# First attention by pairs of heads, and a shorter first round of row maxima

### Which function is being tuned?

```python
x = x + jnp.tanh(g_xattn[0]) * cross_attention_0(layernorm(x), ctx)   # 16 heads of 16, alibi bias
x = x + jnp.tanh(g_ffn[0]) * mx_quantised_linear(layernorm(x))
x = x + jnp.tanh(g_xattn[1]) * cross_attention_1(layernorm(x), ctx)   # 16 heads of 64
x = x + jnp.tanh(g_ffn[1]) * mixture_of_8_experts_top_2(layernorm(x))

# the attention that the change touches
scores = jnp.einsum('bhqd,bhkd->bhqk', q, k) * scale + bias[None]
attn = jax.nn.softmax(scores, axis=-1)
out = jnp.einsum('bhqk,bhkd->bhqd', attn, v)
```

### What was edited?

In iterations 0 to 2 of the first attention a unit is now (pair, tile): all 13 tiles of one pair, then all 13 of the other. The products are still issued for two units at a time; these are now two tiles of one pair. The last iteration keeps its order. The prologue takes only the 8 chunks of the first pair, so that its chunks 4 to 7 need the second half of the keys; the second pair's 8 chunks are spread over the first units of iteration 0. Each pair's maxima are negated, turned and copied by themselves at units 10 and 22 (seven turns in place of four), the projection of query pair 3 moves from the prologue to unit 1, and the value projections of tiles 10 to 12 stand behind the first turn.

```diff
...
 LAG = 2
+FIRST0 = 8
+TURNS0 = {(0, 10): 1, (0, 22): 2, (1, 10): 3, (1, 22): 4, (2, 10): 5, (2, 22): 6}
 WIDE0 = 32
...
-    def __init__(self, n, heads, scale, chunks, turn_at, den_at, out_at, group):
+    def __init__(self, n, heads, scale, chunks, turn_at, den_at, out_at, group, begun=0):
         self.n = n
...
-        self.plan, done = {}, 0
+        self.plan, done = {}, begun - self.chunks if begun else 0
         for s, count in enumerate(chunks):
...
         n, u = divmod(s, self.units)
-        t, j = divmod(u, self.heads // 2)
+        if self.n == 0 and not self.paired(n):
+            j, t = divmod(u, KT)
+        else:
+            t, j = divmod(u, self.heads // 2)
         return n, u, t, j
...
 def program(nc, a, out):
-    maxima = [0, 2, 0, 1, 1, 1, 0, 1, 0, 1, 1, 1, 1, 1, 1, 0, 1, 1, 0, 1, 1, 0, 1, 1, 1, 1]
-    maxima += [1, 0, 1, 1, 0, 1, 0, 0, 1, 0, 1, 0, 0, 0, 0, 1, 1, 1, 1, 1, 1, 0, 1, 1, 1, 0]
-    maxima += [2, 0, 1, 1, 0, 1, 1, 0, 1, 0, 1, 0, 0, 1, 0, 1, 1, 0, 1, 1, 0, 0, 0, 0, 0, 0]
-    L0 = Layer(0, 4, D0 ** -0.5 / KSCALE, maxima, 22, 4, 12, 2)
+    maxima = [1, 1, 1, 1, 1, 1, 0, 1, 1, 0, 1, 1, 1, 1, 1, 1, 1, 1, 1, 0, 1, 0, 2, 0, 1, 1]
+    maxima += [1, 1, 1, 0, 1, 1, 0, 0, 1, 0, 1, 1, 2, 1, 1, 0, 1, 1, 1, 1, 1, 0, 2, 0, 1, 1]
+    maxima += [1, 0, 1, 1, 0, 1, 0, 0, 1, 0, 1, 0, 2, 1, 0, 1, 1, 0, 1, 1, 0, 0, 0, 0, 0, 0]
+    L0 = Layer(0, 4, D0 ** -0.5 / KSCALE, maxima, 22, 4, 13, 2, FIRST0)
     L1 = Layer(1, 2, D1 ** -0.5, 7 * [2, 2, 1, 1, 1, 1, 1, 2, 2, 2, 1, 0, 0], 11, 3, 8, 1)
...
             if l == 0 and n == 0:
-                part, pair, i, qt = c // 8, c // 4 % 2, c // 2 % 2, c % 2
+                pair, part, i, qt = c // 8, c // 4 % 2, c // 2 % 2, c % 2
                 return 2 * pair + i, qt, part
...
         K0BANK = [BANK[b] for b in (0, 1, 2, 3, 4, 5, 6, 2)]
-        q0_bank = lambda p: BANK[{1: 3, 3: 5}.get(p, 7)]
+        q0_bank = lambda p: BANK[{1: 3}.get(p, 7)]
         v0_bank = lambda t: BANK[3 + (t + 1) % 3]
         K0_PARTS = (range(0, 4), range(4, 6), range(6, 2 * NCH))
-        BETWEEN = [("v", 0), ("v", 1), ("v", 2), ("v", 3), ("v", 4), ("v", 5), ("v", 6), ("v", 7), ("v", 8),
-                   ("v", 9), ("v", 10), ("v", 11)]
-        Q0_SLOTS = {(0, 2): 4, (0, 10): 5, (1, 14): 6, (1, 17): 7}
+        BEHIND = 10
+        Q0_SLOTS = {(0, 1): 3, (0, 4): 4, (0, 14): 5, (1, 15): 6, (1, 18): 7}
...
-            for p in range(2, PAIRS - 2):
+            for p in range(2, 5):
                 queries0_rest(p)
-            for v, k in ((0, 0), (0, 1), (1, 0)):
+            split_w1(0, 0)
+            queries0_rest(5)
+            for v, k in ((0, 1), (1, 0)):
                 split_w1(v, k)
...
-                act.wait_ge(m_turned[l], n + 1)
+                act.wait_ge(m_turned[l], (min(2 * n + i, 6) if l == 0 else n) + 1)
                 if l == 0:
...
                 L = LS[l]
-                for i in range(2):
+                for i in range(2 if l else 0):
                     max_row(l, 0, i)
...
                             take_output(l, n - 1)
-                        if l == 0 and 0 < u - L.turn_at <= 2 and n + 1 < L.iters:
-                            max_row(l, n + 1, u - L.turn_at - 1)
+                        if l == 0 and (n, u - 1) in TURNS0:
+                            max_row(0, *divmod(TURNS0[n, u - 1], 2))
+                        if l == 0 and (n, u - 2) == max(TURNS0):
+                            max_row(0, L.iters - 1, 1)
                         for j in range(2):
...
             nc.scalar.activation(GATE[:, :], GRAW, ACT.Tanh).then_inc(gates, 1)
-            for kind, i in BETWEEN:
-                if kind == "v":
-                    take_values0(i)
-                else:
-                    for j in range(2):
-                        queries0_full(i, j)
-            for j in range(2):
-                queries0_full(3, j)
-            take_values0(KT - 1)
+            for t in range(BEHIND):
+                take_values0(t)
+            max_row(0, 0, 0)
+            for t in range(BEHIND, KT):
+                take_values0(t)
             attention(0)
...
                 dve.wait_ge(mx_scored[l], L.chunks * n + c + 1)
-                if l == 0 and c == 0 and n:
-
-                    dve.wait_ge(m_neg[l], n)
+                if l == 0 and c in (0, 8) and n:
+
+                    dve.wait_ge(m_neg[l], 2 * n - 1 + c // 8)
                 bank = MBANK[l][c % len(MBANK[l])]
...
-            def negate_max(l, n):
-                L = LS[l]
-                dve.wait_ge(mx_reduced[l], L.chunks * (n + 1))
-                if n:
-
-                    dve.wait_ge(m_turned[l], n)
+            def negate_max(l, e):
+
+                if l == 0:
+                    dve.wait_ge(mx_reduced[0], 8 * (e + 1) if e < 6 else L0.chunks * L0.iters)
+                else:
+                    dve.wait_ge(mx_reduced[1], L1.chunks * (e + 1))
+                if e:
+
+                    dve.wait_ge(m_turned[l], e)
                 else:
                     dve.wait_ge(consts, 2)
-                if l == 0:
+                if l == 0 and e < 6:
+                    h = e % 2
+                    cols = MS[:, :, :, 32 * h].rearrange("p j i -> p (j i)")
+                    maxima = MX[:, 2 * h:2 * h + 2, :, 0:NCH // 2].rearrange("p j i c -> p (j i) c")
+                elif l == 0:
                     cols = MS[:, :, :, 0:64:32].rearrange("p j i h -> p h (j i)")
...
                             add_heads(l, n - 1)
-                        if u == L.turn_at - 1 and n + 1 < L.iters:
-                            negate_max(l, n + 1)
+                        if l == 0 and (n, u + 1) in TURNS0:
+                            negate_max(0, TURNS0[n, u + 1])
+                        if l == 1 and u == L.turn_at - 1 and n + 1 < L.iters:
+                            negate_max(1, n + 1)
                 if l == 1:
...
                 keys0_low(s)
-            for c in range(L0.chunks):
+            for c in range(FIRST0):
                 chunk_max(0, 0, c)
...
                     pe.wait_ge(k0_lo, 4)
-                elif p == 3:
-                    pe.wait_ge(v0_evac, KT - 2)
                 elif p >= 2:
-                    pe.wait_ge(q0_full, {2: 2, 4: 6}.get(p, 2 * p))
+                    pe.wait_ge(q0_full, {2: 2}.get(p, 2 * p))
                     if p == 6:
...
                             pe.wait_ge(stacked_first, 48)
-                        elif c == L.chunks // 2:
+                        elif c == L.chunks // 4:
                             pe.wait_ge(stacked[0], 48)
-                        if c in (0, L.chunks // 4):
+                        if c in (0, L.chunks // 2):
                             pe.wait_ge(q0_lo, p + 1)
...
-            def turn_maxima(l, n):
-                pe.wait_ge(m_neg[l], n + 1)
-                if n >= 2:
-
-                    pe.wait_ge(x_added[l], n - 1)
-                if l == 0 and n < 3:
-
-                    pe.wait_ge(q0_full, (6, 12, 16)[n])
+            def turn_maxima(l, e):
+                pe.wait_ge(m_neg[l], e + 1)
+                if l == 1 and e >= 2:
+
+                    pe.wait_ge(x_added[1], e - 1)
+                if l == 0:
+
+                    pe.wait_ge(q0_full, (6, 10, 12, 12, 16, 16, 16)[e])
+                    if e:
+                        pe.wait_ge(m_row[0], e)
+                    if e in (3, 5):
+                        pe.wait_ge(on_done[0], e // 2)
+                    elif e in (4, 6):
+                        pe.wait_ge(x_added[0], e // 2 - 1)
                 for j in range(2 if l == 0 else 1):
...
                     pe.wait_ge(osb_done[l], n)
-                if l == 0 and s == 0:
-
-                    pe.wait_ge(q0_full, 8)
                 if l == 1 and t == 0:
...
                                 values1(n + 2, step - NCH - 1)
-                        if u == L.turn_at and n + 1 < L.iters:
-                            turn_maxima(l, n + 1)
+                        if l == 0 and (n, u) in TURNS0:
+                            turn_maxima(0, TURNS0[n, u])
+                        if l == 1 and u == L.turn_at and n + 1 < L.iters:
+                            turn_maxima(1, n + 1)
                         if l == 0 and (n, u) in Q0_SLOTS:
...
             pe.wait_ge(pads, 3)
-            for c in range(L0.chunks):
+            for c in range(FIRST0):
                 chunk(0, 0, c)
...
                     pe.wait_ge(w0_low, 2)
-                if c < len(BETWEEN):
-                    kind, i = BETWEEN[c]
-                    (values0 if kind == "v" else queries0)(i)
+                values0(c)
                 if c == 0:
...
                     pe.wait_ge(k0_lo, 2 * NCH)
-            queries0(3)
-            values0(KT - 1)
+            for t in range(FIRST0, BEHIND):
+                values0(t)
             pe.wait_ge(consts, 4)
             turn_maxima(0, 0)
+            for t in range(BEHIND, KT):
+                values0(t)
             pe.wait_ge(v0_evac, KT)
```

### What did one profiled run look like?

How to read it: one execution, slowest core, us unless ns; L and a number is a source line. 1 busy time by engine, 2 the same in 40 slices (tenths; PEclk the granted TensorE clock), 3 DMA queues, 4 the chain that set the end, 5 groups by cost and what they waited for, 6 DMA issues and landing times.

```text
span 396.4 us, 13779 instructions; the slowest of 8 cores (393.3 to 396.4 us)
## 1 busy us (share of the span) xinstructions
PE 375.8 (95%) x5992; PEld 289.3 (73%) x5992; DVE 292.6 (74%) x504; ACT 251.7 (63%) x464; POOL 170.9 (43%) x178
## 2 busy tenths in 40 slices
PE   7988899999899998899999999999999989999996
PEld 7566456556464974567898888988889857788885
DVE  4888699688555668878878688787887868766443
ACT  2762678787888348676767678576775657344342
POOL 2250138869202201469664656547656685000000
PEclk9999999999999999999999999999999999999999
DMA  7948133231001005202113112231031430000000
GB/s 185 210 85 180 57 107 110 83 107 57 2 3 43 4 2 136 55 2 49 60 43 109 44 43 68 45 107 45 10 99 46 108 107 2 2 2 0 2 2 26
DMA packets 14700, 24.24 MB, mean 61 GB/s; under 512 B 1275, under 2 KB 9852, under 8 KB 14628
## 3 DMA queue, kind: packets, MB, share of 16 engines
q1 hardware_dynamic: 14225, 23.09, 21.9%
q10 hardware_dynamic: 416, 0.28, 0.3%
HBM read 17.37 MB, written 0.26 MB: 44 GB/s over the span
## 4 chain that ended last, share of the span: by engine, by line
PE 61%; DVE 7%; DMA 2%; ACT 1%; issue 1%; SPq 0%; ACTq 0%; DVEq 0%
PE bank L1213 46%; PE bank L1442 11%; DVE MX L929 3%; DMA S<-w 2%; PE bank L1219 1%; DVE U L1015 1%; DVE WQ L1015 1%; PE bank L1470 1%; ACT PB L694 1%; PE bank L1609 1%; DVE R L906 0%; PE bank L1237 0%; PE bank L1493 0%; PE bank L1604 0%; ACT PB L691 0%
## 5 line engine op out<-in xcount | busy, mean ns | idle before, releaser
L929 DVE TENSOR_REDUCE MX<-bank 128x1 f32<-128x401 f32 (+1 forms) x192 | 130.7, 710 | 44.1 <-PE bank L1213 42.4
L560 POOL TENSOR_TENSOR ACC<-ACC,PB 128x512 f32<-128x512 f32 (+1 forms) x77 | 106.2, 1380 | 60.7 <-DVE ACC L1000 32.1
L694 ACT ACTIVATE PB<-bank 128x512 f32<-128x512 f32 (+1 forms) x182 | 106.2, 595 | 33.8 <-PE bank L1213 31.4
L1213 PE MATMUL bank<-U 109*32 109x512 f16 (+1 forms) x920 | 67.6, 355 | 4.7 <-DMA U<-W1H 1.4
L1442 PE MATMUL bank<-PB,U 128*32 128x256 f32 (+2 forms) x520 | 47.8, 379 | 0.3 <-ACT PB L691 0.3
L1213 PEld LDWEIGHTS bank<-U 109*32 109x32 f16 x920 | 26.4, 96 | 26.2 <-ACT PB L694 6.6
L1442 PE MATMUL bank<-PB,R 128*64 128x256 f32 (+1 forms) x312 | 41.7, 380 | 0.0
L1213 PE MATMUL bank<-QA,R 128*64 128x256 f16 x312 | 39.8, 273 | 1.6 <-ACT PB L694 1.3
L1213 PE MATMUL bank<-QB,R 128*64 128x256 f16 x312 | 39.7, 272 | 0.0
L1213 PE MATMUL bank<-W1H,CTH 128*64 128x128 f16 (+2 forms) x338 | 37.1, 219 | 0.0
L1213 PE MATMUL bank<-W1H,CTL 128*64 128x128 f16 (+2 forms) x338 | 37.1, 219 | 0.0
(11 more groups left out here) (196 smaller groups left out, 772.1 us busy)
## 6 DMA issues: line engine op xcount, KB each, us to landing
S<-w SPq DMA_DIRECT2D x14, 512.0 KB, 5.4
R<-R SPq DMA_DIRECT2D x12, 200.1 KB, 3.2
U<-W1H SPq DMA_DIRECT2D x6, 200.1 KB, 4.8
U<-ctx_t SPq DMA_DIRECT2D x3, 400.0 KB, 8.9
R<-wk SPq DMA_DIRECT2D x2, 512.0 KB, 4.0
R<-wv SPq DMA_DIRECT2D x2, 512.0 KB, 4.6
WQ<-wq SPq DMA_DIRECT2D x2, 512.0 KB, 4.0
WO<-wo SPq DMA_DIRECT2D x2, 512.0 KB, 4.5
```

Source lines behind the costliest of these rows:

```text
L560: nc.gpsimd.tensor_tensor(out=ACC[0:kr, n % 2, :], in0=ACC[0:kr, n % 2, :], in1=PB[0:kr, s % PR, :], op=ALU.add).then_inc(p_added, 1)
L694: nc.scalar.activation(PB[0:kr, s % PR, :], SBANK[s % 2][0:kr, :], ACT.Exp, scale=L.scale).then_inc(exp_done[l], 1)
L929: nc.vector.tensor_reduce(MX[:, i, qt, part:part + 1], scores, axis=axis, op=ALU.max).then_inc(mx_reduced[l], 1)
L1213: last = mm(o[at:to], lhs[:, at:to], rhs, **flags)
```

### How fast was the old version?

| | |
|---|---|
| median of 3 runs | 399.99 us (398.66 to 416.79) |
| the profiled execution | 398.3 us, span of its slowest core 396.4 us |
| TensorE matmul busy | 375.8 us (95%) |
| VectorE busy | 292.6 us (74%) |
| ScalarE busy | 251.7 us (63%) |
| GpSimd busy | 170.9 us (43%) |
| row maxima of both attentions on VectorE (line 929) | 130.7 us in 192 reductions; the 64 of the first attention take 0.98 to 1.0 us each |
| products of exponents and values (line 1442) | 47.8 us in the group shown by the page, 520 matmuls |
| first score of the first attention | starts at 43.59 us |
| granted TensorE clock | 1.0 over the whole span |

### What did the forecast say?

TensorE was taken to bound the first attention. Products +17, chunks +3.2, query projection +0.9, turns +0.5 and prologue -0.5 gave +21 us; less one for idle times, the forecast was 419.5 us, range 414 to 423.

### Did it help?

New time over old: 1.0255, so slower.

The changed kernel is slower: the ratio of its time to that of the kernel before is 1.0255 (95% interval 1.0232 to 1.0279). Its profiled execution took 409.3 us, with a span of 407.4 us on the slowest core, against 398.3 and 396.4 us before. Six of its ten timed runs lay between 429 and 433 us with one die at a lower clock, where the other four took 408.6 to 410.1 us; the ratio and all that follows compare undisturbed runs and dies.

A forecast was written before the change was run, and what follows sets the result against it.

The forecast's parts named there:

- The main cause: First attention's products: two tiles of one pair write two 32-row output parts instead of four, each group 0.43 us dearer.
- The price of the products: First attention, iterations 0 to 2: 3 x 13 groups of products, each 0.43 us dearer, +17 us.
- all of it on the bounding engine: First attention: the products' whole +17 us falls on TensorE, read as busy 9.95 of 10 us.
- The count: Iterations 0 to 2 of the first attention: 3 x 13 groups of products become dearer.
- all-or-nothing alternative: Products: part choice costs nothing or neighbouring scores fill free parts; about 402 us; within 2% was given 0.10.
- The prologue's gain: Prologue's end: first score at about 43.1 instead of 43.59, -0.5 us.
- the landing of the second half of the keys: Prologue: the second half of the keys lands at 35.04, and chunks 4 to 7 now wait for it.
- the prediction's own sum: Prologue after the keys land: four chunks and nine value projections of 0.65 us each, first score at about 43.1.
- The work moved into the loop: First attention's loop: eight chunks +3.2 us, query projection 3 about 0.9 us, three more turns about 0.5 us.
- less one: Whole sum: one us taken off for small idle times in the last iteration that the later start may cover.

### Why the prediction missed the size

**The main cause was right.** Since the change, the products of exponents and values that are issued together belong to two key tiles of one pair of heads and go to two 32-row parts of the output bank instead of four. That alone makes the kernel slower: with only the destination of these products altered so, and everything else as before, it took 1.0272 times the time of before (1.0241 to 1.0304), where the change itself gave 1.0255 (1.0232 to 1.0279). With the new order kept and the products spread over four parts again the ratio was 0.9996 (0.9964 to 1.0027). The Trainium skill, "TensorEngine Tiling (Array Packing)", section Tiling Modes, says that different tiles of the array can load weights and multiply in parallel, and that each tile is bound to certain partitions. The traces agree: eight records hold the engine for 0.44 us when they go to four parts and for 0.86 us when they go to two.

**The price of the products was overstated, 17 us where 10.0 to 10.6 were measured.** This term is most of the miss. The loop is read here from the first score of the first attention to the copy of the output that ends the third iteration. It took 66.7 us before and 81.9 us after; with the products on two parts in the old order it took 77.3 us, 10.6 more than before, and with them on four parts in the new order 71.8 us, 10.0 less than the changed kernel. The prediction took 0.43 us for each of 39 groups of eight records, all of it on the bounding engine. Two steps of that failed:

- The count. In each of the three iterations one group holds the last tile of the first pair and the first tile of the second, and so still writes four parts. 36 groups are dearer: 15.5 us.
- "All of it on the bounding engine." The prediction read TensorE as full from one stretch of 10 us, busy for 9.95. But between the two marks its weight loads waited 10.1 us for exponents and maxima, mostly beside matmuls whose ends are modelled, and in the third iteration it was busy for 19.02 of 20.20 us even so. With these 36 groups issued twice in the old order, four parts each time, 15.5 us of plain extra work lengthened the loop by 12.0 us. The other 3.5 us fit the waits, which fell from 10.1 us to under 2.

That leaves 1.4 us between the doubled products and the products on two parts, and 0.6 us between the old and the new order. The 1.4 us would fit matmuls of the next score that start beside the products, which the prediction had only as an all-or-nothing alternative, or the weight loads that the doubled products add. Neither was separated, and the 0.6 us stay open.

**The prologue's gain was understated, 0.5 us where 4.2 were measured.** The prediction read the end of a pause of TensorE at 35.04 as the landing of the second half of the keys. The profile names no DMA for that pause, it says "issue", and the pause stood inside a value projection, which needs no key of that half. The ninth chunk of the kernel before, the first that reads the second half, had started at 32.33 without any gap before it:

```profile
32.22 0.32 PE L1213 MATMUL bank<-S,CTL 128*32 128x256 f16 x4
32.33 0.55 PE L1213 MATMUL bank<-U 109*32 109x401 f16 x8
```

And of the eight cores of that execution only two show such a pause at all, 0.93 and 0.88 us. In the changed kernel, whose fifth chunk does wait for that DMA, the wait ended at 30.44. With the landing moved 4.6 us forward the prediction's own sum (four chunks and nine projections) gives 43.1 - 4.6 = 38.5; the first score came at 39.35, after a pause of 0.56 us that again has no releaser and 0.48 us of waiting for ScalarE. The 4.2 us are those of the slowest core in each profile; by the means of the eight cores the first score came 3.9 us sooner.

**The work moved into the loop was sized about right.** Eight chunks, a query projection and three turns were put at 4.6 us; with the products four abreast the loop is 5.2 us longer than before.

**The sum as it should have been:** 10.0 for the products, 5.2 for the moved work, 4.2 off for the prologue: 11.0 us, the difference of the two spans. The prediction had 17 + 4.6 - 0.5, less one, and so 20 us. It was 7 us too high on the products and nearly 4 us too low on the prologue's gain, and both misses pointed the same way, out of its range. The first score about 4 us sooner and 5.2 us more in a full loop nearly cancel, and that is why the new order with the products four abreast took the time of before.

### What carries over to other kernels?

When matmuls use only a part of the array's columns, a new loop order has to be judged by which output rows stand next to each other in the instruction stream: here eight neighbours on two sets of rows held TensorE for 0.86 us, and on four sets for 0.44 us. Work moved out of a prologue with idle time into a full loop comes back at its price there, 5.2 us in this case. And before a pause is used as the time of an event, look at what the profile names as its releaser and whether the other cores show it; a pause that says "issue" dates nothing.

### What did the runs show of the hardware?

- The parts of the array do not march in step. Two matmuls of the next score, which stand behind all eight products in the program, started at 81.33, while four of the eight product records, begun at 81.08, were still to start (two at 81.51 and two at 81.72).
- Adding to the same addresses in succession costs nothing here beyond sharing the rows: moving every second tile's sum to other columns of the same bank left the ratio at 1.0252, against 1.0255.
- TensorE paused once near the end of the prologue without a releaser, inside a value projection. Before, two of the eight cores show it (0.88 and 0.93 us), after, five (0.23 to 0.83 us), and at different places of the work. What causes it stays open.
